# A tile of 32 bytes in front of the token rows and operands of a perceiver layer

## The chip, the cores and the metric

One core of a Trainium2 chip runs the whole layer as one program. The metric is the device time of one execution in microseconds.

## The reference

A layer of a perceiver with 256 token rows of 512 values, a context of 4,096 rows, and three parts that each add to the rows, all in float32:

```
x = x + xattn(layernorm(x), ctx, ctx, wq, wk, wv, wo)     # one head of 512, keys and values: 4,096 context rows
                                                          # and the 256 rows themselves
x = x + attn(layernorm(x), Wqa, Wqb, Wkva, Wkvb, Wo)      # 16 heads, low-rank queries (192) and keys/values (128),
                                                          # 64 rotated columns, causal
x = x + ffn(layernorm(x))                                 # 32 experts of 512 x 256 x 512, each row takes 8 of them by
                                                          # a router with groups, and one shared expert of 512
```

An expert is `silu(h @ w_gate) * (h @ w_up) @ w_down`. The kernel computes all 32 for all rows and weights them; the shared expert is cut into two of 256 columns, so there are 34.

## The kernel before

The kernel is one function, `perceiver_layer` (from line 113), with a block of instructions for each engine. Its matmuls work on float32 values that are split in two parts: `w_hi` is the weight rounded to the type that TensorE multiplies, `w_lo` the rest, and likewise `xt_hi` and `xt_lo` for the token rows, transposed. A product is three matmuls: hi x hi, hi x lo, lo x hi. In the functions `product` (lines 443, 446, 447), `added` (451, 454, 455) and `gate_or_up` (1013) `pe.matmul(out, a, b)` takes `a` as the stationary operand, which is loaded as weights, and `b` as the moving one, whose columns stream through. In the rows of the profile the moving operand stands first: `bank<-xt_hi,w_lo` is xt_hi moving over w_lo.

Weights come by DMA from SyncE's queue into `raw` (two slots). ScalarE rounds them into `w_hi` (line 291), VectorE subtracts into `w_lo` (line 296), TensorE uses both. The order on every engine is written out by hand with semaphores; the stages in time are:

- normalized rows, queries and keys (to 31.7 us): `xt` moving, weights stationary;
- scores of the context (lines 451 to 455): the queries in `operands` moving, the context in `w_hi`, `w_lo` stationary;
- values and the product of probabilities and context (`times_context`): probabilities in `operands` moving, context stationary; lines 599 and 600 add the probabilities up with the constant tile `shares` as the stationary operand;
- latent attention, eight pairs of heads: mostly both operands in `operands`; the rotated queries have `rope_w` moving (lines 443 to 447 and 747);
- experts: gate and up (line 1013, function `gate_up`) with `xt` moving and the weights stationary, down (function `down`, lines 443 to 447) with the weights moving in rows of 512 columns and the hidden rows `h_hi`, `h_lo` in `operands` stationary. The router has `xt` moving over `rw_hi`, `rw_lo`.

The tiles in SBUF are allocated by `sb(name, shape)` in the order in which they are written, one after the other along the 128 partitions. The order and the bytes in each partition: `raw`, `w_hi`, `w_lo` (24,576 each), `smalls` (5,632), `first_rows` (5,120), `zero_r` (512), `xn` (4,096), `var_eps`, `power`, `rstd` (24 each), `top_row`, `row_sum` (8 each), `weights` (272), `xt_hi`, `xt_lo` (4,096 each), `rope_raw` (8,192), `tops` (3,072), `parts` (2,048), `rw_hi`, `rw_lo` (512 each), `stat` (48), `mean_var` (16), `row_inv` (8), `m_bias`, `m_sum`, `m_inv` (16 each), `rope_w` (16,384), `q_neg`, `q_root` (8 each), `shares` (512), `apart` (224, used by nothing), `operands` (47,104), `score_rows` (34,816). All offsets inside `operands` that the products use are multiples of 64 bytes; the scores' and context's operands and the hidden rows of the experts are slices of it.

Of the kernel before, what the change touches and what calls it, by code (L numbers as in the profile page):

```python
# [35 lines left out]
P = 128  # L36
# [76 lines left out]
def perceiver_layer(nc, x, small, wq, wk, wv, wo, ctx_t, ctx_n, w_qkv, w_rope, w_mla, w_exp, out):  # L113
    with ExitStack() as ctx:
        def sb(name, shape, dt=F32):
            return ctx.enter_context(nc.sbuf_tensor(name, shape, dt))
# [18 lines left out]
        top_row = sb("top_row", [P, 2])  # L135
        row_sum = sb("row_sum", [P, 2])
        weights = sb("weights", [P, 2, NE])
        xt_hi = sb("xt_hi", [P, NC, T], F32R)
        xt_lo = sb("xt_lo", [P, NC, T], F32R)
        rope_raw = sb("rope_raw", [P, 4, 512])[:, :, :]  # L140
# [1805 lines left out]
```

## Time and profile before

| | us |
|---|---|
| median of 3 runs | 527.21 |
| lowest and highest | 521.53, 528.78 |
| the profiled execution | 526.09 |
| its span, first to last instruction | 524.3 |
| TensorE busy | 512.9 |
| VectorE busy | 402.3 |
| ScalarE busy | 301.6 |

The profile is of one execution. PE is TensorE's matmuls, PEld its loads of weights, DVE is VectorE, ACT is ScalarE. Matmuls overlap in their pipeline: the time that a row gives for one (281 ns for 256 columns) is longer than the distance to the start of the next.

### The profile page before, as it was taken

Reading aid. Unit: us, or ns where it says so; the run is one execution under the profiler, and the core shown is the slowest. Engines: PE = TensorE matmul, PEld = TensorE weight load, DVE = VectorE, ACT = ScalarE, POOL = GpSimd, SP = SyncE. Lnnn points to the kernel's source line nnn. Section 1 sums busy time; section 2 is a strip of 40 time slices with the busy share of each in tenths; the row PEclk is TensorE's granted clock in tenths of the full one; section 3 lists DMA queues with packets and bytes.
Section 4 is the critical chain, followed back from the end, with each engine's and each line's share of the span. In section 5 each row is a group of like instructions: output and inputs, shape, how many; then the busy total and the mean of one; then the engine's idle time right before and its main releaser. Section 6 shows DMA issues by size and latency. Waiting matters only on the chain.

```text
span 524.3 us, 10261 instructions
## 1 busy us (share of the span) xinstructions
PE 512.9 (98%) x3798; PEld 476.1 (91%) x3798; DVE 402.3 (77%) x627; ACT 301.6 (58%) x437; POOL 29.5 (6%) x49
## 2 busy tenths in 40 slices
PE   8999999999889999989999999999999999999997
PEld 7999989999679989779989999999999999999997
DVE  6777688987798888776987776768677776767675
ACT  5755567763476776637546465554646465554641
POOL 1000000000641131010000000000000000000000
PEclk9999999999999999999999999999999999999999
DMA  8775634665212322606354646465564646465521
GB/s 283 298 233 171 207 113 126 207 183 158 93 37 77 126 101 91 221 21 241 121 195 168 211 158 223 146 223 171 189 195 165 217 151 228 145 219 170 190 70 40
DMA packets 19460, 86.25 MB, mean 165 GB/s; under 512 B 2160, under 2 KB 2416, under 8 KB 19312
## 3 DMA queue, kind: packets, MB, share of 16 engines
q1 hardware_dynamic: 19440, 85.99, 48.9%
q8 instruction: 12, 0.20, 0.1%
q14 instruction: 8, 0.07, 0.0%
HBM read 85.46 MB, written 0.52 MB: 164 GB/s over the span
## 4 chain that ended last, share of the span: by engine, by line
PE 84%; DVE 9%; ACT 3%; DMA 2%; issue 1%; POOL 0%; ACTq 0%; DVEq 0%; SPq 0%
PE bank L1013 32%; PE bank L443 12%; PE bank L446 11%; PE bank L447 11%; PE bank L451 4%; PE bank L454 4%; PE bank L455 4%; DVE w_lo L296 2%; DMA raw<-ctx_t_dram 1%; PE bank L792 1%; ACT w_hi L291 1%; PE bank L812 1%; DVE score_rows L1411 1%; DVE operands L1416 1%; PE bank L773 1%
## 5 line engine op out<-in xcount | busy, mean ns | idle before, releaser
L291 ACT CAST w_hi<-raw 128x768 fp32r<-128x768 f32 (+3 forms) x158 | 159.4, 1039 | 98.4 <-PE bank L1013 83.6
L296 DVE TENSOR_TENSOR w_lo<-raw,w_hi 128x1280 fp32r<-128x1280 f32 (+3 forms) x156 | 183.3, 1212 | 14.9 <-ACT w_hi L291 13.6
L1013 PE MATMUL bank<-xt_hi,w_lo 128*128 128x256 f32 x512 | 107.3, 281 | 0.0
L1013 PE MATMUL bank<-xt_hi,w_hi 128*128 128x256 f32 x512 | 107.3, 281 | 0.0
L1013 PE MATMUL bank<-xt_lo,w_hi 128*128 128x256 f32 x512 | 107.2, 281 | 0.0
L1013 PEld LDWEIGHTS bank<-xt_hi,w_hi 128*128 128x128 f32 x512 | 82.5, 188 | 2.6
L1013 PEld LDWEIGHTS bank<-xt_lo,w_hi 128*128 128x128 f32 x512 | 81.3, 190 | 0.0
L1013 PEld LDWEIGHTS bank<-xt_hi,w_lo 128*128 128x128 f32 x512 | 80.7, 190 | 0.0
L443 PE MATMUL bank<-w_hi,operands 128*128 128x512 f32 (+1 forms) x194 | 75.7, 390 | 1.5 <-DVE operands L344 1.0
L446 PE MATMUL bank<-w_lo,operands 128*128 128x512 f32 (+1 forms) x194 | 74.0, 382 | 0.0
L447 PE MATMUL bank<-w_hi,operands 128*128 128x512 f32 (+1 forms) x194 | 73.7, 380 | 0.0
L1716 DVE SCALAR_TENSOR_TENSOR first_rows<-bank,weights,first_rows 128x512 f32<-128x512 f32 x66 | 49.2, 750 | 24.8 <-PE bank L447 24.8
L1728 DVE TENSOR_TENSOR operands<-score_rows,operands 128x512 fp32r<-128x512 f32 x32 | 22.1, 692 | 40.5 <-ACT operands L1311 40.5
L451 PE MATMUL bank<-operands,w_hi 128*128 128x256 f32 x160 | 45.1, 282 | 1.1 <-DVE operands L344 0.6
L454 PE MATMUL bank<-operands,w_hi 128*128 128x256 f32 x160 | 44.2, 276 | 0.0
L455 PE MATMUL bank<-operands,w_lo 128*128 128x256 f32 x160 | 44.2, 276 | 0.0
L447 PEld LDWEIGHTS bank<-w_hi,operands 128*128 128x128 f32 x194 | 36.4, 188 | 7.6
L443 PEld LDWEIGHTS bank<-w_hi,operands 128*128 128x128 f32 x194 | 36.5, 188 | 7.4 <-DVE operands L344 1.1
L446 PEld LDWEIGHTS bank<-w_lo,operands 128*128 128x128 f32 x194 | 36.5, 188 | 5.1
L319 ACT ACTIVATE operands<-bank 128x512 fp32r<-128x512 f32 (+1 forms) x59 | 32.3, 576 | 14.4 <-PE bank L447 8.3
L1305 ACT ACTIVATE score_rows<-bank 128x512 f32<-128x512 f32 x32 | 19.2, 599 | 37.0 <-PE bank L1013 37.0
L323 DVE TENSOR_TENSOR operands<-bank,operands 128x512 fp32r<-128x512 f32 (+1 forms) x59 | 36.9, 662 | 2.9 <-ACT operands L319 2.2
(202 smaller groups left out, 863.3 us busy)
## 6 DMA issues: line engine op xcount, KB each, us to landing
raw<-w_exp_dram SPq DMA_DIRECT2D x34, 896.0 KB, 4.8
raw<-w_exp_dram SPq DMA_DIRECT2D x34, 640.0 KB, 5.6
raw<-ctx_t_dram SPq DMA_DIRECT2D x16, 512.0 KB, 4.6
raw<-ctx_n_dram SPq DMA_DIRECT2D x16, 512.0 KB, 4.2
raw<-w_mla_dram SPq DMA_DIRECT2D x8, 512.0 KB, 3.6
raw<-w_mla_dram SPq DMA_DIRECT2D x8, 448.0 KB, 3.7
raw<-wq_dram SPq DMA_DIRECT2D x4, 256.0 KB, 5.4
raw<-wk_dram SPq DMA_DIRECT2D x2, 512.0 KB, 7.2
```

What stands on the lines that cost most here:

```text
L291: act.copy(w_hi[:, t.slot, at:at + n], raw[:, t.slot, at:at + n]).then_inc(hi_split[k], 1)
L296: eng.tensor_tensor(w_lo[:, t.slot, at:at + n], raw[:, t.slot, at:at + n], w_hi[:, t.slot, at:at + n].bitcast(F32), ALU.subtract) \
L319: act.activation(hi, bank[b][rows, at:at + n], ACT.Copy, scale=scale).then_inc(ev_hi, 1)
L323: dve.tensor_tensor(lo, bank[b][rows, at:at + n], hi.bitcast(F32), ALU.subtract) \
L443: ins = pe.matmul(o, a[0], b[0], start=start, stop=False)
L446: pe.matmul(o, a[0], b[1], start=False, stop=False)
L447: return pe.matmul(o, a[1], b[0], start=False, stop=stop)
L451: ins = pe.matmul(o, a[0], b[0], start=start, stop=False, skip_group_check=True)
L454: pe.matmul(o, a[0], b[1], start=False, stop=False, skip_group_check=True)
L455: return pe.matmul(o, a[1], b[0], start=False, stop=stop, skip_group_check=True)
L1013: return pe.matmul(bank[b + u][:, m * T:m * T + T], a[:, t.slot, at + m * P:at + m * P + P], x[:, c, :], start=c == 0 and a is w_hi and x ...
L1716: dve.scalar_tensor_tensor(out=res[:, h, :], in0=bank[b][:, :], scalar=w, in1=res[:, h, :], op0=ALU.mult, op1=ALU.add).then_inc(res_done, 1)
```

## The change

One tile of 32 bytes in each partition is allocated between `weights` and `xt_hi`. Nothing reads or writes it. All tiles allocated after it lie 32 bytes higher.

```diff
         weights = sb("weights", [P, 2, NE])
+        near = sb("near", [P, 8])
         xt_hi = sb("xt_hi", [P, NC, T], F32R)
         xt_lo = sb("xt_lo", [P, NC, T], F32R)
```

## Rows read from the trace of the kernel before

**Rows 1.** The page: span, busy time and instructions of each engine.
```profile
span 524.3 us, 10261 instructions
PE 512.9 (98%) x3798; PEld 476.1 (91%) x3798; DVE 402.3 (77%) x627; ACT 301.6 (58%) x437; POOL 29.5 (6%) x49
```
**Rows 2.** The page: the chain that ended last, share of the span by engine and line.
```profile
PE 84%; DVE 9%; ACT 3%; DMA 2%; issue 1%; POOL 0%; ACTq 0%; DVEq 0%; SPq 0%
PE bank L1013 32%; PE bank L443 12%; PE bank L446 11%; PE bank L447 11%; PE bank L451 4%; PE bank L454 4%; PE bank L455 4%; DVE w_lo L296 2%; DMA raw<-ctx_t_dram 1%; PE bank L792 1%; ACT w_hi L291 1%; PE bank L812 1%; DVE score_rows L1411 1%; DVE operands L1416 1%; PE bank L773 1%
```
**Rows 3.** Waits of TensorE, the longest: total us, times, longest us.
```profile
PE bank L792 <- ACT score_rows L1188: 1.3, 1, 1.3
```
**Rows 4.** Table by stretch: length, busy us of PE, PEld, DVE, ACT, POOL, clock, DMA.
```profile
31.68:73.00 41.32, 41.32 (x342) 40.02 (x341) 28.22 (x35) 23.08 (x32) 0.00 (x0) 1.00 0.60 196
...
263.00:524.30 261.30, 258.43 (x1830) 242.05 (x1830) 191.23 (x218) 138.95 (x163) 0.00 (x0) 1.00 0.52 174
```
**Rows 5.** Timeline of TensorE, score stage: start us, duration, what.
```profile
44.83 0.28 PE L455 MATMUL bank<-operands,w_lo 128*128 128x256 f32 x1
...
46.19 0.28 PE L455 MATMUL bank<-operands,w_lo 128*128 128x256 f32 x1
```
**Rows 6.** The chain in order of time, expert stage: start us, us, what.
```profile
266.22 5.66 PE bank L1013 x48
...
510.40 5.66 PE bank L1013 x48
```
**Rows 7.** Timeline of TensorE, an earlier expert (two matmuls to a row).
```profile
259.04 0.39 PE L1013 MATMUL bank<-xt_hi,w_hi 128*128 128x256 f32 x2
...
259.95 0.39 PE L1013 MATMUL bank<-xt_hi,w_lo 128*128 128x256 f32 x2
```
**Rows 8.** Timeline of TensorE, the router's matmuls, first and last of eleven.
```profile
243.57 0.28 PE L446 MATMUL bank<-xt_lo,rw_hi 128*32 128x256 f32 x1
...
244.77 0.28 PE L447 MATMUL bank<-xt_hi,rw_lo 128*32 128x256 f32 x1
```
**Rows 9.** Timeline of TensorE, down products of one expert, first and last of twelve.
```profile
271.71 0.40 PE L443 MATMUL bank<-w_hi,operands 128*128 128x512 f32 x1
...
274.25 0.39 PE L447 MATMUL bank<-w_hi,operands 128*128 128x512 f32 x1
```
**Rows 10.** Timeline of TensorE, products with shares.
```profile
113.10 0.40 PE L599 MATMUL bank<-operands,shares 128*128 128x512 f32 x1
113.34 0.40 PE L600 MATMUL bank<-operands,shares 128*128 128x512 f32 x1
```
**Rows 11.** Timeline of TensorE, products with rope_w moving.
```profile
139.05 0.39 PE L446 MATMUL bank<-rope_w,operands 128*128 128x512 f32 x1
139.28 0.40 PE L447 MATMUL bank<-rope_w,operands 128*128 128x512 f32 x1
```
**Rows 12.** Groups by line and shape, one of three alike: count | busy us, mean ns.
```profile
L1013 PE MATMUL bank<-xt_hi,w_lo 128*128 128x256 f32 x512 | 107.3, 281 | 0.0
L446 PE MATMUL bank<-w_lo,operands 128*128 128x512 f32 x174 | 68.5, 394 | 0.0
L454 PE MATMUL bank<-operands,w_hi 128*128 128x256 f32 x160 | 44.2, 276 | 0.0
L446 PE MATMUL bank<-operands,w_hi 128*128 128x256 f32 x128 | 35.5, 278 | 0.0
```
**Rows 13.** Instructions that write rope_w: ns min/median/max, first and last start us.
```profile
L1116 ACT CAST rope_w<-rope_raw x2: 1053/1054/1055, 20.9 to 21.9; 128x1024 fp32r<-128x1024 f32 x2
L1383 DVE TENSOR_TENSOR rope_w<-rope_raw,rope_w x2: 1220/1220/1221, 22.1 to 23.2; 128x1024 fp32r<-128x1024 f32 x2
```
**Rows 14.** Groups by line and shape, the same work on w_hi and w_lo.
```profile
L291 ACT CAST w_hi<-raw 128x1024 fp32r<-128x1024 f32 x80 | 83.0, 1050 | 91.0 <-PE bank L1013 83.6 <-PE bank L447 4.5 <-DMA raw<-ctx_t_dram 2.0
L296 DVE TENSOR_TENSOR w_lo<-raw,w_hi 128x1024 fp32r<-128x1024 f32 x79 | 95.7, 1219 | 8.3 <-ACT w_hi L291 7.1
```
**Rows 15.** DMA issues: count, KB each, median us from issue to landing.
```profile
rope_raw<-w_rope_dram SPq DMA_DIRECT2D x1, 1024.0 KB, 10.3
```

## The prediction

> **What bounds the kernel now.** I read the page's busy shares first [rows 1]: TensorE is busy for 512.9 of 524.3 us, VectorE for 77%. Then the chain that ended last [rows 2]: 84% of it is TensorE, and L1013 alone (gate and up of the experts) is 32%. Then the waits of TensorE [rows 3]: the longest is 1.3 us, so almost nothing is left to wait for. The table by stage [rows 4] says the same of each stretch: in the score stage TensorE is busy for 41.32 of 41.32 us, in the expert stage for 258.43 of 261.30, and the granted clock is 1.00 in both, the level of 2.4 GHz. So the time is the number of matmuls times the distance between their starts, and a change of addresses can act only through that distance.
>
> The view that counts is therefore the timeline of TensorE, of which the reader should take the starts and leave the durations, which overlap. In the score stage [rows 5] twelve matmuls of 256 columns start within 46.19 - 44.83 = 1.36 us: 113.3 ns each. In the expert stage [rows 6] 48 of the same shape take 5.66 us: 117.9 ns each, and this row comes 30 times alike. In one expert before that [rows 7] the same line with the same tiles runs at (259.95 - 259.04)/8 = 113.8 ns. The router's matmuls [rows 8] run at (244.77 - 243.57)/10 = 120 ns. Three paces for one shape, then: about 113.3 (fast), 117.9 (mixed) and 120 (slow). Matmuls of 512 columns take twice that, 226.6 and 240 at the ends; the down products of the experts [rows 9] run between, (274.25 - 271.71)/11 = 230.9 ns.
>
> **What the change moves.** In the program as built `raw` starts at byte 16,512 of each partition and every tile follows the one before, its start rounded up to 32 bytes. With the sizes in the code, `w_hi` lies at 41,088, `w_lo` at 65,664, `weights` at 105,760 to 106,032, `xt_hi` at 106,048, `rope_w` at 128,800, `shares` at 145,248, `operands` at 145,984, `score_rows` at 193,088. `near` takes 106,048 to 106,080, so everything from `xt_hi` on moves up by exactly 32 bytes; `raw`, `w_hi`, `w_lo`, `smalls`, `first_rows` and `xn` stay. No instruction is added, removed or moved, no queue sees another order and no wait is added: that part of the sum is 0.
>
> On a grid of 128 bytes (my choice, as the largest on which the tiles below still differ), `w_hi` and `w_lo` are at 0, `xt_hi`, `xt_lo`, `operands`, `rw_hi` and `rw_lo` at 64, `rope_w` at 32, `shares` at 96. While a matmul streams its moving tile, the weights of the next one are loaded (PEld is busy for 476.1 us beside PE [rows 1]), so what may matter is the distance from the stationary tile to the moving one. Scores, context and experts: 64 - 0 = 64. Router: 64 - 64 = 0, and that is the slow 120. Distance 64 shows the fast and the mixed pace, so the distance alone does not decide; the streams also fall in step in one way or another, and then the expert stage keeps its pace to the last digit shown [rows 6].
>
> After the change `xt_hi`, `xt_lo` and `operands` stand at 96, `w_hi` and `w_lo` still at 0: distance 96 for experts, scores and context. For the down products (moving `w_hi` at 0, stationary `operands`) it goes from 64 to 32. Where both tiles move, nothing changes: the products within `operands`, the router, `shares`, `rope_w`.
>
> Distance 96 occurs already in two places. The products with `shares` (64 - 96) start 240 ns apart [rows 10], the slow pace. Those with the moving `rope_w` (32 - 64) start 230 ns apart [rows 11], which is 115 for 256 columns. Neither shows the fast pace. Distance 32 occurs nowhere; its bounds are the ends above, 226.6 and 240.
>
> **The sum**, with the counts of [rows 12], against the profiled execution's 526.09 us (the span of 524.3 and 1.8 around it; the median of the three runs, 527.21, is 1.1 more):
> - Experts, 3 x 512 = 1,536 matmuls of L1013, now 117.9 ns. At 115 it is 1,536 x -2.9 = -4.5 us, at 120 it is +3.2 us. The middle of the two places at distance 96 is 117.5, which I take: -0.6 us.
> - Scores and context, 3 x 160 + 3 x 128 = 864 matmuls. From 113.3 to 115 it is +1.5 us, to 120 it is +5.8 us, to 117.5 it is +3.6 us, which I take. This counts the whole context at the fast pace of [rows 5] now.
> - The products of 512 columns with `w_hi` or `w_lo` moving, 3 x 174 = 522, now 230.9 ns. Bounds 522 x -4.3 = -2.2 us and 522 x 9.1 = +4.8 us. With no row at distance 32 I keep 0, which lies between.
> - VectorE and ScalarE on the moved tiles. `rope_w` is off a grid of 64 bytes already, and writing it takes 1054 ns on ScalarE and 1220 on VectorE [rows 13], where the same shape in `w_hi` and `w_lo` takes 1050 and 1219 [rows 14]: 0. What hides a loss here is VectorE's slack, 191.2 busy of 261.3 us in the expert stage [rows 4]: it would have to get a third slower on everything before it sets the pace.
> - The one load whose target moves, `rope_raw`, 1 MB in 10.3 us [rows 15]. The first context tile comes behind it in the same queue, so it is not sure to be hidden. No load of before has such a target; between 0 and a tenth of it, 1 us, I take 0, as its length and order stay.
>
> Sum: -0.6 + 3.6 = +3.0 us, and 526.1 + 3.0 = 529.1 us, 0.4% over the median.
>
> **The rivals.**
> 1. *All these streams fall into the fast pace.* [Rows 7] show that the experts' line can run so. Experts 1,536 x -4.6 = -7.1 us, 512 columns -2.2 us: 516.8. Against it: no row at distance 96 is fast, and 30 experts in a row were not at 64.
> 2. *All these streams fall into the slow pace.* For it: [rows 8] and [rows 10], where the distance is not 64. 3.2 + 5.8 + 4.8 = +13.8 us: 539.9, on the slow side. It passes the mark of 2% once two of the three groups are near 120 and the third no faster than now. Against it: [rows 11].
> 3. *Position plays no part*, and the paces come from order and start alone: 526.1. For it: distance 64 shows two paces. Against it: three places with another distance, none of them fast.
>
> The Trainium skill speaks for rival 3: "TensorE: Matmul & The Clock Gate", under "Step-by-step: what each phase is for", has TensorE read the moving operand and the weights through two independent ports of SBUF, so that loading the next weights takes nothing from the running matmul. By it the sum is 0 and the time 526.1; the trace agrees in the score stage at 113.3 and leaves open why the router takes 120.
>
> **How the numbers follow.** Forecast (a mix of paces at distance 96) 0.44; rival 1 0.20; rival 2 0.13; rival 3 0.18; something not listed, such as a stall dearer than the slow pace or the moved load, 0.05. The predicted time is that of the forecast, 529.1. The range goes from rival 1 to just under rival 2, 517 to 539, and leaves out 2 in 10 at most: half of rival 1, the upper part of rival 2, and what is dearer still. A measurement of this kernel tells about 2% from no change, that is 516.7 and 537.8 about the median. Rival 1 lies on the lower mark, so half of it: faster 0.10. Rival 2 but for a little of it, and the unlisted case: slower 0.17. Same 0.73. The three runs before differ by 7 us, which is as much as a pace of the experts is worth, so a few microseconds may well drown.
>
> **What would show it.** In the profile after: the row of 48 matmuls of L1013 in the chain (5.66 us now; 5.44 is rival 1, 5.76 rival 2); the starts of the score stage (113.3 now; 115 to 120 forecast); the products of 512 columns (230.9 now). `shares`, `rope_w` and the router should keep their paces, as their distances stay. VectorE's and ScalarE's durations should not move. The prediction is wrong if a pace leaves 113 to 120, if a duration on another engine grows with the offset, or if the expert stage settles at 113.3.

## The result, and the profile after

| | before | after |
|---|---|---|
| median | 521.81 us (10 runs, 519.61 to 528.78) | 531.68 us (10 runs, 531.40 to 533.47) |
| the profiled execution | 526.09 us | 531.64 us |
| its span | 524.3 us | 529.9 us |

The ratio is 1.0183, with a 95% interval of 1.0147 to 1.0219. The change makes the kernel slower, by an amount that lies about the mark of 2%. The median is 9.9 us higher, but between the two profiled executions there are only 5.6 us. The two numbers part because the profiled execution of before was not a usual one of its kernel, and that is told below.

The page after: span, instructions and busy shares, as in [rows 1], and the chain that ended last, as in [rows 2].

```profile
span 529.9 us, 10261 instructions
PE 520.1 (98%) x3798; PEld 482.1 (91%) x3798; DVE 402.6 (76%) x627; ACT 301.6 (57%) x437; POOL 29.5 (6%) x49
...
PE 88%; DVE 7%; ACT 3%; issue 1%; POOL 0%; ACTq 0%; DVEq 0%; POOLq 0%
```

As many instructions as before on every engine; the busy times of VectorE, ScalarE and GpSimd stand within 0.3 us. TensorE alone has grown, by 7.2 us. All lines of the code are one higher, so L1014 is L1013 of before.

The table by stretch after, with the windows of [rows 4] (length, busy us of PE, PEld, DVE, ACT, POOL, clock, DMA), and TensorE's longest wait, as in [rows 3].

```profile
31.68:73.00 41.32, 41.32 (x339) 40.47 (x339) 27.12 (x32) 21.52 (x28) 0.00 (x0) 1.00 0.59 195
263.00:524.30 261.30, 260.98 (x1844) 243.78 (x1843) 192.07 (x224) 141.07 (x167) 0.00 (x0) 1.00 0.51 172
```
```profile
PE bank L793 <- ACT score_rows L1189: 1.3, 1, 1.3
```

The score stage is full as it was and gets three matmuls fewer into the same 41.32 us. The granted clock is 1.00 in both stretches, the level of 2.4 GHz, before and after, so the clock takes no part. The longest wait is unchanged. What is left is the distance between the starts of matmuls (its *pace* below).

The timeline of TensorE after: score stage, first and last of 13 starts (answers to [rows 5]); the router's matmuls, first and last of ten ([rows 8]); the down products of one expert, first and last of twelve ([rows 9]).

```profile
44.63 0.28 PE L456 MATMUL bank<-operands,w_lo 128*128 128x256 f32 x1
...
46.05 0.28 PE L456 MATMUL bank<-operands,w_lo 128*128 128x256 f32 x1
...
247.43 0.28 PE L448 MATMUL bank<-xt_hi,rw_lo 128*32 128x256 f32 x1
...
248.45 0.28 PE L448 MATMUL bank<-xt_hi,rw_lo 128*32 128x256 f32 x1
...
275.46 0.39 PE L444 MATMUL bank<-w_hi,operands 128*128 128x512 f32 x1
...
278.02 0.40 PE L448 MATMUL bank<-w_hi,operands 128*128 128x512 f32 x1
```

Scores: (46.05 - 44.63)/12 = 118.3 ns, where [rows 5] had 113.3. Down: (278.02 - 275.46)/11 = 232.7 ns, where [rows 9] had 230.9. The router went the other way, (248.45 - 247.43)/9 = 113.3 ns against 120 in [rows 8], although both of its tiles moved up together.

The chain in order of time after, two experts (answers to [rows 6]):

```profile
269.95 5.68 PE bank L1014 x48
...
278.42 5.68 PE bank L1014 x48
```

5.68/48 = 118.3 ns, against 117.9 before. Where the 5.6 us between the two profiled executions lie, from the starts of the first matmul of each stretch: rows, queries, keys and the first 96 score products (these run from 20.0 us on) +1.0; the steady loop over the rest of the context's scores (32.64 to 34.08 us) +1.4; what follows up to the steady loop of the context products +0.2; that loop, 36.71 to 37.37, +0.7, and what follows it +0.3; the loop over the latent heads +0.2 and its end -0.1; the loop over 30 experts (253.26 to 254.97) +1.7; the end +0.1.

The other 4.3 us of the 9.9 are no work of the change: they lie between the profiled execution of before, 526.09 us, and the median of its kernel, 521.81. A second profile of the very same kernel before was taken beside the experiments. It took 519.82 us with a span of 518.0. Its chain in order of time, and its down products, first and last of twelve:

```profile
307.22 5.47 PE bank L1013 x48
...
315.43 5.47 PE bank L1013 x48
```
```profile
304.31 0.39 PE L443 MATMUL bank<-w_hi,operands 128*128 128x512 f32 x1
...
306.83 0.39 PE L447 MATMUL bank<-w_hi,operands 128*128 128x512 f32 x1
```

The experts run here at 5.47/48 = 114.0 ns and the down products at (306.83 - 304.31)/11 = 229.1 ns, from the first to the last of the 30 alike, and the loop over them takes 247.25 us: 6.0 less than the 253.26 of the first profile. One and the same loop of one and the same kernel thus runs at one of two paces. But it is not the whole execution that is fast or slow. The products of `xt` with the weights in the first stage have the same distance as the experts, and there this second profile is the slower of the two; the timeline, first and last of 13 starts:

```profile
12.06 0.28 PE L446 MATMUL bank<-xt_lo,w_hi 128*128 128x256 f32 x1
...
13.47 0.28 PE L446 MATMUL bank<-xt_lo,w_hi 128*128 128x256 f32 x1
```

This is (13.47 - 12.06)/12 = 117.5 ns, where the first profile has the same products from 11.99 to 13.35 us, 113.3. And [rows 7] have one of the first profile's experts at 113.8, just before its loop runs at 117.9. So each stretch has its own pace, and the two profiles part in time by that of the longest one, the loop over 30 experts. Of 62 executions of before, over all comparisons, 38 took 519.3 to 523.7 us and 24 took 525.7 to 529.4. The prediction's profile was of the upper group. The kernel after shows only one: its ten times lie within 2.1 us.

### The profile page after: what moved, and what is told of

Same layout as the page of the kernel before. It is cut to its first block, busy times and chain, and to the rows that moved or that the text cites. A ratio compares the mean times of both kernels' runs of the same rounds, so it can differ in the third digit from the quotient of the medians.

```text
span 529.9 us, 10261 instructions
## 1 busy us (share of the span) xinstructions
PE 520.1 (98%) x3798; PEld 482.1 (91%) x3798; DVE 402.6 (76%) x627; ACT 301.6 (57%) x437; POOL 29.5 (6%) x49
## 4 chain that ended last, share of the span: by engine, by line
PE 88%; DVE 7%; ACT 3%; issue 1%; POOL 0%; ACTq 0%; DVEq 0%; POOLq 0%
PE bank L1014 32%; PE bank L444 13%; PE bank L447 12%; PE bank L448 12%; PE bank L452 4%; PE bank L455 4%; PE bank L456 4%; DVE w_lo L297 2%; PE bank L498 1%; PE bank L793 1%; PE bank L813 1%; DVE score_rows L1412 1%; DVE operands L1417 1%; PE bank L774 1%; ACT w_hi L292 1%
## 5 line engine op out<-in xcount | busy, mean ns | idle before, releaser
L1014 PE MATMUL bank<-xt_hi,w_hi 128*128 128x256 f32 x512 | 107.6, 281 | 0.0
L1014 PE MATMUL bank<-xt_lo,w_hi 128*128 128x256 f32 x512 | 107.5, 281 | 0.0
L1014 PE MATMUL bank<-xt_hi,w_lo 128*128 128x256 f32 x512 | 107.3, 281 | 0.0
L1014 PEld LDWEIGHTS bank<-xt_hi,w_hi 128*128 128x128 f32 x512 | 82.8, 188 | 2.9
L1014 PEld LDWEIGHTS bank<-xt_lo,w_hi 128*128 128x128 f32 x512 | 80.9, 188 | 0.0
L1014 PEld LDWEIGHTS bank<-xt_hi,w_lo 128*128 128x128 f32 x512 | 80.7, 188 | 0.0
L452 PE MATMUL bank<-operands,w_hi 128*128 128x256 f32 x160 | 45.7, 286 | 0.7 <-DVE operands L345 0.6
L456 PE MATMUL bank<-operands,w_lo 128*128 128x256 f32 x160 | 45.0, 281 | 0.0
L455 PE MATMUL bank<-operands,w_hi 128*128 128x256 f32 x160 | 45.0, 281 | 0.0
```

The costliest lines, as they stand in the source:

```text
L452: ins = pe.matmul(o, a[0], b[0], start=start, stop=False, skip_group_check=True)
L455: pe.matmul(o, a[0], b[1], start=False, stop=False, skip_group_check=True)
L456: return pe.matmul(o, a[1], b[0], start=False, stop=stop, skip_group_check=True)
L1014: return pe.matmul(bank[b + u][:, m * T:m * T + T], a[:, t.slot, at + m * P:at + m * P + P], x[:, c, :], start=c == 0 and a is w_hi and x ...
```

## The experiments

Each diff is against the kernel after. What decides, as these runs show, is the distance in bytes from the stationary tile to the moving one, which is given modulo 256: `w_hi` and `w_lo` lie at 128 on that grid, `xt` and `operands` at 64 before (distance 64 - 128 = -64) and at 96 after (-32). The first expectations still use the grid of 128 of the prediction.

### The kernel before once more

The edit takes the tile away again.

```diff
-        near = sb("near", [P, 8])
```

> The kernel before, profiled once more. Its ten times lie between 519.6 and 528.8 us, those of the changed kernel between 531.4 and 533.5. Theory G (64 bytes): what counts is whether moving and stationary tile differ by a multiple of 64 bytes. If they do, the two streams can fall in step in one way or another, and the pace is one of a few fixed ones (113.3, 117.9, 120 ns for 256 columns), which one is chance; if they don't, the pace is about 118 always. G expects a profile in which most stages have the paces of the first profile of before, but some another one: the experts' row of 48 at 5.44 us where the time is near 520, at 5.66 where it is near 526. Theory D (128 bytes: the distance itself sets the pace) expects the same paces as in the first profile, and the spread then comes from elsewhere. Theory O (the moving tile's own offset) expects the same as D.

Measured: 519.82 us, the profile just shown. Theory G expected a changed pace of the experts, D and O did not. At the distance of before the experts' pace differs between executions of one kernel, by something that no run here shows, and the base of the prediction's sum was the dearer of its two values.

### A tile of 64 bytes

```diff
-        near = sb("near", [P, 8])
+        near = sb("near", [P, 16])
```

> The tile is 64 bytes long in place of 32: xt and operands stand at 0 of 128 bytes, like w_hi and w_lo, so their distance is 0 in place of 64. Theory G (only the distance against 64 bytes counts): like the kernel before, 519 to 529 us, score stage at 113.3 ns. Theory D (on a grid of 128 bytes distance 0 is the slow one, as the router's 120 ns of before suggested): experts and scores at 120, 535 us and more. Theory O (offset of the moving tile from a multiple of 64): like before.

Measured: 533.32 us, ratio 1.0198 (1.0125 to 1.0270). The timeline of the scores, first and last of 13 starts, and the chain:

```profile
44.72 0.28 PE L452 MATMUL bank<-operands,w_hi 128*128 128x256 f32 x1
...
46.16 0.28 PE L452 MATMUL bank<-operands,w_hi 128*128 128x256 f32 x1
```
```profile
287.71 5.75 PE bank L1014 x48
```

Scores (46.16 - 44.72)/12 = 120.0 ns, experts 5.75/48 = 119.8. The tiles of these products stand on multiples of 64 bytes again, and it is the slowest of all for these two. That only the distance against 64 bytes counts (G) falls.

### A tile of 96 bytes

```diff
-        near = sb("near", [P, 8])
+        near = sb("near", [P, 24])
```

> The tile is 96 bytes long: xt and operands at 32 of 128 bytes, distance 32 to the weights. Theory G: like the changed kernel, 530 to 534 us, scores and experts at about 118 ns, and no wide spread. Theory D: distance 32 is not 96, so any time between 517 and 540 us. Theory O: like the changed kernel.

Measured: 528.53 us, ratio 1.0104 (1.0032 to 1.0176). The same views:

```profile
44.65 0.28 PE L452 MATMUL bank<-operands,w_hi 128*128 128x256 f32 x1
...
46.05 0.28 PE L452 MATMUL bank<-operands,w_hi 128*128 128x256 f32 x1
```
```profile
285.62 5.60 PE bank L1014 x48
```

(46.05 - 44.65)/12 = 116.7 ns for both: an odd multiple of 32 bytes is quicker here than the even one of 64. The pace follows the distance, not how round the address is.

### The tile in front of the weights, so that all operands move together

```diff
+        near = sb("near", [P, 8])
         w_hi = sb(...)
...
-        near = sb("near", [P, 8])
         xt_hi = sb("xt_hi", [P, NC, T], F32R)
```

> The tile of 32 bytes stands in front of w_hi in place of xt_hi: w_hi, w_lo and all tiles after them move up together, only raw stays. All distances between moving and stationary tiles are those of the kernel before, but every tile that TensorE reads is 32 bytes off a multiple of 64 (rope_w and shares apart). Theories G and D: like the kernel before, 519 to 529 us, scores at 113.3 ns. Theory O (a tile that starts off a multiple of 64 bytes costs by itself): like the changed kernel or slower, 530 us and more. If VectorE or ScalarE mind the offset, their durations on w_hi and w_lo (1219 and 1050 ns for 1,024 columns) grow.

Measured: 520.86 us, ratio 0.9977 (0.9932 to 1.0022): as before. The timeline of the scores, the chain (of an execution of 526.28 us), and VectorE's and ScalarE's work on the moved `w_lo` and `w_hi`:

```profile
44.72 0.28 PE L452 MATMUL bank<-operands,w_hi 128*128 128x256 f32 x1
...
46.08 0.28 PE L452 MATMUL bank<-operands,w_hi 128*128 128x256 f32 x1
```
```profile
283.28 5.66 PE bank L1014 x48
```
```profile
L297 DVE TENSOR_TENSOR w_lo<-raw,w_hi 128x1024 fp32r<-128x1024 f32 x79 | 95.7, 1219 | 7.6 <-ACT w_hi L292 6.4
L292 ACT CAST w_hi<-raw 128x1024 fp32r<-128x1024 f32 x80 | 82.9, 1048 | 90.3 <-PE bank L1014 83.6 <-PE bank L448 4.6 <-DMA raw<-ctx_t_dram 1.7
```

`xt` and `operands` lie 32 bytes up as in the change, and so do the weights: (46.08 - 44.72)/12 = 113.3 ns. This is the run that settles the main question. The operands' own offset (O) costs nothing; their position towards the weights does. With it both paces of the experts are back, too (times of 519.94 to 527.16). And 79 instructions on VectorE and 80 on ScalarE with all their targets off the 64-byte grid take 1219 and 1048 ns, as in [rows 14].

### Only the token rows moved

```diff
-        apart = sb("apart", [P, 56])
+        apart = sb("apart", [P, 48])
```

> The tile of 32 bytes stays, but the unused tile before operands is 32 bytes shorter: xt is moved (96 of 128 bytes), operands and score_rows are back at 64. Theory D (the distance from the stationary to the moving tile on a grid of 128 bytes sets the pace; 64 gives 113.3 ns or, by chance, a mix of 117.8; 96 gives 118.4): gate and up of the experts at 118.4 in every run, so 1,536 x (118.4 - 113.8) = +7.1 us on the quick runs of before, and the rows' stage +0.7; scores at 113.3. 526 to 529 us, with little spread. Theory L (what VectorE and ScalarE read and write at the moved addresses counts too): less than half of the loss, 521 to 525 us.

Measured: 527.60 us, ratio 1.0078 (1.0033 to 1.0123). The scores, whose `operands` is back in its place, and the experts:

```profile
44.68 0.28 PE L455 MATMUL bank<-operands,w_hi 128*128 128x256 f32 x1
...
46.04 0.28 PE L455 MATMUL bank<-operands,w_hi 128*128 128x256 f32 x1
```
```profile
283.90 5.68 PE bank L1014 x48
```

Scores 113.3 ns, experts 118.3: here each stage takes the pace of its own pair of tiles.

### Only operands and what follows moved

```diff
-        near = sb("near", [P, 8])
...
-        apart = sb("apart", [P, 56])
+        apart = sb("apart", [P, 64])
```

> No tile in front of xt, but the unused tile before operands is 32 bytes longer: operands and score_rows are moved, xt stays. Theory D: scores and context at 118.4 (+1.4, +0.7 and about +0.7 us in the stages around), down products from 228.8 to 233 (32 experts x 12 x 4.3 ns = +1.6), gate and up at 113.8 or, by chance, 117.8 as before: 523 to 525 us in the quick runs, 6 more in the others. Theory L: more than half of the loss of 10 us, 526 us and more, without a pace that explains it.

Measured: 531.21 us, ratio 1.0153 (1.0067 to 1.0240), a miss. The scores, and the experts, whose two tiles both lie as before:

```profile
44.71 0.28 PE L455 MATMUL bank<-operands,w_lo 128*128 128x256 f32 x1
...
46.13 0.28 PE L455 MATMUL bank<-operands,w_lo 128*128 128x256 f32 x1
```
```profile
286.42 5.66 PE bank L1013 x48
```

Scores 118.3 ns, as after. The time is one that L allows, but the paces explain it, so nothing speaks for work of VectorE or ScalarE. The miss is the experts: their four times of 530.4 to 531.75 and the profile's 117.9 ns fit the dearer pace alone, 6 us above the expectation's. Whether a disturbed neighbour stage makes that pace certain, or four runs fell on it by chance, four runs don't tell; the run with the hidden rows, below, bears on it.

### A tile of 128 bytes

```diff
-        near = sb("near", [P, 8])
+        near = sb("near", [P, 32])
```

> The tile is 128 bytes long, so that on a grid of 128 bytes nothing moves. Theory D: like the kernel before, 519 to 529 us, scores at 113.3 ns. Rival R (the grid is wider than 128 bytes, or what counts is the moved distance itself): another pace for the scores, and a time over 529 us or under 519.

Measured: 529.85 us, ratio 1.0128 (1.0041 to 1.0216).

```profile
44.67 0.28 PE L455 MATMUL bank<-operands,w_hi 128*128 128x256 f32 x1
...
46.08 0.28 PE L455 MATMUL bank<-operands,w_hi 128*128 128x256 f32 x1
```

The timeline of the scores has (46.08 - 44.67)/12 = 117.5 ns. On the grid of 128 that the prediction chose, nothing has moved in this kernel, and yet its pace is not that of before: D as stated falls.

### The hidden rows 64 bytes higher inside operands

```diff
-        near = sb("near", [P, 8])
...
-        h_hi, h_lo = op(0, 2, 512), op(1024, 2, 512)
+        h_hi, h_lo = op(16, 2, 512), op(1040, 2, 512)
```

> The kernel before with the hidden rows h_hi and h_lo of the experts 64 bytes higher in operands; all else as before. The down products then have distance 0, for which the run with the tile of 64 bytes showed 229.2 ns, no more than the 228.8 to 230.9 of distance 64. Theory D: gate and up keep distance 64, so they stay at 113.8 or 117.8; the question is which. If the pace that they take is handed on from the down products before them, another down pattern may hand on the quick one in every run: 519 to 521 us and little spread, against 519 to 529 before. If it is set elsewhere, the spread stays as it is: 519 to 529. If distance 0 is as dear for 512 columns as for 256, down goes to 240: +4 us.

Measured: 525.82 us, ratio 1.0044 (1.0005 to 1.0082). The down products, first and last of six, and the chain:

```profile
306.68 0.39 PE L443 MATMUL bank<-w_hi,operands 128*128 128x512 f32 x1
...
307.81 0.39 PE L447 MATMUL bank<-w_hi,operands 128*128 128x512 f32 x1
```
```profile
284.44 5.65 PE bank L1013 x48
```

Down goes to (307.81 - 306.68)/5 = 226 ns, the lower end of the prediction's bounds, at distance 0, the very distance at which the scores are slowest. But the experts, whose two tiles lie as before, stay at 117.7 ns, and all twelve times lie above 524.7 us. Beside them the kernel before was in its upper group in 13 of 23 executions, so twelve of twelve is hardly chance: something besides the distance of an expert's own two tiles bears on its pace, and which it is stays open. The kernel gains about 1.3 us against the upper group of before (median 527.1) and loses to the lower one. No better kernel.

### Tiles of 256 and of 512 bytes

```diff
-        near = sb("near", [P, 8])
+        near = sb("near", [P, 64])
```
```diff
-        near = sb("near", [P, 8])
+        near = sb("near", [P, 128])
```

> The tile is 256 bytes long. The run with 128 bytes showed scores at 117.8 ns, so the grid on which the distance counts is wider than 128 bytes. Grid of 256: the distance is as before, scores at 113.3, 519 to 529 us. Grid of 512 (or more): another distance (192 of 512 where before has -64), so another pace, between 116 and 120 if it goes on as with 32, 64, 96 and 128 bytes: 527 to 534 us.

> The tile is 512 bytes long. Grid of 256 or 512: the distance is as before, scores at 113.3 ns, experts at 113.8 or 117.8, 519 to 529 us. No grid (each byte of distance counts, or the place in memory): another pace, 527 us and more.

Measured: 521.07 us (one execution), and 520.26 us with ratio 1.0010 (0.9978 to 1.0042). The scores with the tile of 512 bytes, first and last of 13 starts:

```profile
44.80 0.28 PE L452 MATMUL bank<-operands,w_hi 128*128 128x256 f32 x1
...
46.16 0.28 PE L452 MATMUL bank<-operands,w_hi 128*128 128x256 f32 x1
```

Both kernels have the scores at 113.3 ns and the experts at 5.47/48 = 114.0. A shift by 256 bytes is no shift; that of 128 was one. So the paces repeat every 256 bytes and not every 128.

### A distance of -128, with the weights moved too

```diff
+        front = sb("front", [P, 16])
         w_hi = sb(...)
...
-        near = sb("near", [P, 8])
+        near = sb("near", [P, 112])
```

> w_hi, w_lo and the small tiles 64 bytes higher, xt and all after it 512 bytes: from the stationary weights to the moving tiles the distance is -128 on a grid of 512, 64 bytes back from before in place of forward. If the paces fall off on both sides of -64, scores are at 116 to 120 ns and the time is 527 to 534 us. If every distance below -64 is as good, scores are at 113.3; whether the experts then still change between 113.8 and 117.8 by chance is open: 519 to 529 us, or 519 to 521 if not.

Measured: 532.10 us, ratio 1.0227 (1.0198 to 1.0256). The weights move up by 64 bytes and `xt`, `operands` by 512.

```profile
44.67 0.28 PE L457 MATMUL bank<-operands,w_lo 128*128 128x256 f32 x1
...
46.10 0.28 PE L457 MATMUL bank<-operands,w_lo 128*128 128x256 f32 x1
```
```profile
287.22 5.70 PE bank L1015 x48
```

The timeline has (46.10 - 44.67)/12 = 119.2 ns for the scores (118.7 over the whole loop), the chain 5.70/48 = 118.8 for the experts. `xt` and `operands` stand at 64 on the grid of 256, where they were before, and the kernel is as slow as the changed one: once more the position of one towards the other.

### Only w_lo moved

```diff
         w_hi = sb(...)
+        front = sb("front", [P, 48])
         w_lo = sb(...)
+        behind = sb("behind", [P, 16])
...
-        near = sb("near", [P, 8])
```

> Only w_lo is moved: 192 bytes in front of it and 64 behind, so that all after it move by 256, which the runs with 256 and 512 bytes showed to change nothing. From w_lo to the queries and to xt the distance is now 0 on a grid of 256 (120 ns in the run with 64 bytes), from w_hi it stays -64 (113.3). In the score stage three matmuls repeat: w_hi with the high part of the queries, w_hi with the low part, w_lo with the high part. Theory C (what counts is the load of the next weights that runs beside a matmul): the second of the three is slow, as w_lo is loaded beside it, 120 ns to the next start, and the first and third stay at 113.3. Theory S (what counts is the matmul's own stationary tile): the third is slow. Either way the stage is at about 115.6 on average. If the streams stay out of step for longer than one matmul, all three are slow, 117 to 120, and the run does not tell. In time: 2 to 6 us over the quick runs of before, 522 to 530 us.

Measured: 531.65 us, ratio 1.0169 (0.9899 to 1.0438, two runs). The distance stays -64 towards `w_hi` and becomes 0 towards `w_lo`. Four neighbouring starts of the scores:

```profile
46.56 0.29 PE L456 MATMUL bank<-operands,w_hi 128*128 128x256 f32 x1
46.69 0.28 PE L457 MATMUL bank<-operands,w_lo 128*128 128x256 f32 x1
46.81 0.28 PE L453 MATMUL bank<-operands,w_hi 128*128 128x256 f32 x1
46.93 0.29 PE L456 MATMUL bank<-operands,w_hi 128*128 128x256 f32 x1
```

Averaged over the steady loop, 90 starts each, L453 is followed after 121.7 ns, L456 after 127.7 and L457 after 117.3. If a matmul's own stationary tile set its pace (S), L457 over `w_lo` would be the slow one; it is the quickest, so S falls for the scores. L456 is the slowest, and it is the one beside which the weights out of `w_lo` are loaded. That points to the load beside the stream (C), but by C the other two should have kept 113.3, and they did not. The two other stages of the same run speak against both: the context products, in the same order, average 117.8, 117.8 and 117.6 ns where no wait lies between, and the experts' three 118.1, 118.0 and 117.5, so that no product stands out. Neither S nor C is shown.

## Why the prediction came out as it did

The forecast was 529.1 us in a range of 517 to 539; the measured 531.68 lies inside, 2.6 us over. Slower was expected, and within 2%; the median ratio of 1.018 is just there, its interval reaches beyond. The path is the one foreseen: TensorE's starts alone, through the place of one tile towards the other. But the base, three sizes and the grid were off. The predicted change was +3.0 us, 0.4% over a median of 527.21; measured were +9.9 us, 1.8% over 521.81. That the time itself came out close is owed to the pace of 117.5 ns, taken for the experts after: on a base of 519.82 with 114.0 ns the same paces give +5.4 + 3.6 us, 528.8, so the wrong base cancels out of the time and not out of the change. That 117.5 was near is in part luck: it is the middle of two paces of another shape, 240 and 230 ns for 512 columns, each read from a single pair of starts, and the first of them varies from pair to pair (below).

**Where a change of addresses can act** (only through the distance of starts): held. Stage times, the longest wait and the counts agree, and no other engine's busy time grew by more than 0.3 us. But "almost nothing is left to wait for" hid a little: TensorE's waits before 26.12 and 89.10 us, for VectorE's `w_lo` and `operands`, shrank from 0.48 to 0.16 and from 0.49 to 0.24 us, and took back 0.6 us of what the slower pace cost.

**The experts' term** failed: -0.6 us predicted from "now 117.9 ns" to 117.5. The pace after, 118.3, was near. The base was wrong. 117.9 is what [rows 6] show, but only the upper group of executions runs so; with 114.0 as the pace of the usual one the term is 1,536 x (118.3 - 114.0) = +6.6 us, the largest of all. [Rows 7], at 113.8 with the same tiles, were the hint, and rival 1 used them only for what could be gained. The three times shown, 521.53 to 528.78, also told it; the prediction named their spread, "as much as a pace of the experts is worth", and let the sum stand on the dearer profile.

**Scores and context**: +3.6 us predicted, 2.9 in the profiled pair: 1.6 over the context's scores, 1.0 over the context products and some 0.3 in the latent heads, where 96 of the 480 score products counted in [rows 12] lie. The pace was well chosen, 118.3 for 117.5. The waits named above hid 0.6. And the context was not "at the fast pace" throughout. The timeline of the kernel before, first and last of 16 context products, reads

```profile
91.43 0.28 PE L443 MATMUL bank<-operands,w_hi 128*128 128x256 f32 x1
...
93.20 0.28 PE L443 MATMUL bank<-operands,w_hi 128*128 128x256 f32 x1
```

which is (93.20 - 91.43)/15 = 118.0 ns: part of the context already ran at the mixed pace. Averaged over its 384 products it ran at 114.8 ns.

**A term was left out**: the products of `xt` with the weights in the first stage, 96 of 256 columns, whose tiles part as the experts' do. At 118.3 for 113.6 ns on average they are +0.45 us. Of the rest of the 1.0 us by which this stretch grew, 0.4 come before the first of them, which starts at 9.46 for 9.05 us and at 9.65 in the run that leaves `xt` in its place, so no pace of theirs made it.

**The products of 512 columns**: 0 predicted with bounds of -2.2 and +4.8. They take 232.7 instead of 230.9 ns, by this 522 x 1.8 = +0.9 us; against the 229.1 of the other execution +1.9. Inside the bounds, but not nothing.

**VectorE, ScalarE, the load**: 0 predicted, and so it is. The instructions that write `rope_w`, and the load of `rope_raw`, after (answer to [rows 13] and [rows 15]):

```profile
L1117 ACT CAST rope_w<-rope_raw x2: 1046/1048/1050, 21.8 to 22.7; 128x1024 fp32r<-128x1024 f32 x2
L1384 DVE TENSOR_TENSOR rope_w<-rope_raw,rope_w x2: 1219/1222/1225, 22.9 to 24.0; 128x1024 fp32r<-128x1024 f32 x2
```
```profile
rope_raw<-w_rope_dram SPq DMA_DIRECT2D x1, 1024.0 KB, 10.4
```

1054 and 1220 ns before, 1048 and 1222 now; 10.3 us and 10.4. The tile shifted by 32 bytes costs these engines nothing that shows.

**The grid of 128 bytes** failed; the 128-byte run shows it. **That the router keeps its pace** failed: 120 before, 113.3 after, at the same distances both times, and some 117 in the second profile of the kernel before. So its 120 ns, which the prediction took as the mark of distance 0, was no measure of the distance; modulo 256, only every other of its weight chunks of 128 bytes is at 0, the rest at -128. For the scores distance 0 is indeed the slowest, at 120.0, but [rows 8] did not prove that. The 240 ns of `shares` in [rows 10] are not the only pace of their place either. In the same trace two of them start 230 ns apart,

```profile
82.32 0.40 PE L599 MATMUL bank<-operands,shares 128*128 128x512 f32 x1
82.55 0.40 PE L600 MATMUL bank<-operands,shares 128*128 128x512 f32 x1
```

and after the change, at the same distance, such pairs (but for one behind a wait) stand 229 to 240 ns apart, with 232 to 240 before. For `rope_w`, from its second product to its third, it is 231 to 235 before and 230 to 240 after.

**The rivals.** Rival 3, that position plays no part, falls with the runs of 64 and 96 bytes and of the tile in front of the weights. The Trainium skill, "TensorE: Matmul & The Clock Gate", "Step-by-step: what each phase is for", lets the weights and the moving operand come through two independent ports, so that the load takes nothing from the matmul. The prediction drew from it that no shift matters, and these runs, 113.3 to 120.0 ns for one shape, show that it does; whether the load is what costs, they leave open. Rival 2, all slow, was overpriced: even where scores and experts do reach 120 (the 64-byte run), down stays at 229 ns instead of 240, and the time is 533.3, not 539.9. Rival 1, all fast, did not occur at any distance but the old one. One remark beside the rivals does not add up: that the mark of 2% is passed once two of the three groups are near 120. The dearest two give 5.8 + 4.8 = +10.6 us, 536.7, and the prediction's own mark is 537.8.

**What stays open**: why a distance that is not -64 costs 3 to 7 ns for each matmul, and whether the load beside it is the cause; what decides, at -64, between 114.0 and 117.9 ns for a whole stretch of an execution; why the order of distances is another one for products of 512 columns with the roles exchanged (226 to 229 at 0, 232.7 at +32, 230.9 or 229.1 at +64). No kernel was faster than the one before; that with the 512-byte tile equals it.

## What to carry to other kernels

Where TensorE is full, read its starts, and write beside each pair of operands the distance of their addresses modulo 256 bytes: padding that no instruction touches made this kernel about 2% slower, and the same padding in front of both tiles changed nothing. Before a sum is made, look whether the times of the base fall into groups and whether the profiled execution is of the usual one; here the two groups lie 6 us apart, about as much as the largest term of the change. A pace seen once (the router's, that of `shares`) is one sample of several paces at that place, not a property of its distance.

## What the runs showed of the hardware

The distance between starts of float32 matmuls of 128x128 by 256 columns, by the distance of the moving tile from the stationary one modulo 256 bytes; scores from the timelines, experts from the chain:

| distance | kernel | scores, ns | experts, ns |
|---|---|---|---|
| -128 | weights +64, operands +512 | 119.2 (118.7 over the loop) | 118.8 |
| -64 | before; tile in front of the weights; 256; 512 | 113.3 | 114.0 or 117.9 |
| -32 | after | 118.3 | 118.3 |
| 0 | 64 bytes | 120.0 | 119.8 |
| +32 | 96 bytes | 116.7 | 116.7 |
| +64 | 128 bytes | 117.5 | 117.7 |

One distance of the six that were tried reaches 113.3 ns, and the kernel before happens to stand on it; -96 and +96 were not tried. At that distance, and there alone in these runs, the experts have two paces, and the one taken holds for all 30 of the loop, while another stage of the same execution can have the other (first stage 117.5 ns and experts 114.0 in the second profile of before); the kernel after, at -32, shows one, and its times spread over 2.1 us where those of before spread over 9.2.
